# Plain float32 for the first product, and the raw weights' loads on ScalarE's list

### What is the reference?

```python
# conditioning, 128 sequences of 32 tokens
q_emb = relu(cond @ W3 + b3)
xc = (32 * x + x.sum(axis=1, keepdims=True)) * q_emb[:, None, :]
h = relu(xc @ W2 + b2)                                    # 4096 x 256
# router and shared part
scores = softmax(h @ gate_weight.T)                       # 64 columns
w_dense = top 6 of scores, zero elsewhere
flat = w_dense[:, inv_mapping]                            # 8 experts of 8 adapters
scalar = flat.sum(-1)
soft = softmax(where(flat == 0, -1e9, flat), axis=-1)
sh = (silu(h @ sh_gate.T) * (h @ sh_up.T)) @ sh_down.T
# one expert, with w = soft[:, e]; each W has low-rank adapters qa, qb
xe = h + w @ mask_up.T
out_e = lin_down(silu(lin_gate(xe, w)) * lin_up(xe, w), w)
# lin(v) = v @ W.T + scale * sum_k w_k * (v @ qa_k.T @ qb_k.T)
return x + sum_e scalar[:, e] * out_e + sh
```

### What was edited?

W2 and the conditioned input are no longer split: `h_products` multiplies them as plain float32, two matmuls for each output half in place of six, and the copies and subtractions that made their parts are gone (`condition_high`, `condition_low`, those of the first chunk, and W2's). W2 has a place of its own, so DVE's next `xc` waits for the product and no longer for the split. For experts 2 to 7 the raw weights and scales are loaded by three transfers that ScalarE issues at the end of its step 7 (`next_expert`), where SyncE issued them in steps 7 and 8. On POOL, a step's piece and the adapters' split come ahead of its two scale products, one step earlier than before in relation to them.

```diff
@@ -59,6 +59,7 @@
 
 SGW = 3 * 2 * P
 BW2, BSG, BSD = 0, KH * H, KH * H + KH * SGW
+RSG, RSD = 0, KH * SGW
 BOOT = BSD + 3 * H
 CONSTS = P + 3
 NEG = -1.0e9
@@ -136,27 +137,26 @@
         RA = sb("arena_r", 16 * CH + 2 * SPLITW, F32R)
         FA = sb("arena_f", 13 * CH)
         used = 2 * KH * CH + CH + 5 * TT * E + TT * (E + F) + TT * E + 2 * CH + TT * 8 + 2 * TT + 2 * TT * F + KH * CB
-        LEFT = 13 * CH - used - CH
-
-
-        (W2s, SGs, SDs, xcs, hSs, sfs) = carve(
-            RA, [2 * KH * H, 2 * KH * SGW, 2 * 3 * H, 2 * KH * CH, 3 * 2 * CH, 2 * CH])
-        W2s = W2s.rearrange("p (s k m) -> p s k m", s=2, k=KH)
+        LEFT = 13 * CH - used - CH - KH * H
+
+
+        (_, SGs, SDs, _, hSs, sfs) = carve(
+            RA, [2 * CH, 2 * KH * SGW, 2 * 3 * H, 4 * CH, 3 * 2 * CH, 2 * CH])
         SGs = SGs.rearrange("p (s k m) -> p s k m", s=2, k=KH)
         SDs = SDs.rearrange("p (s b m) -> p s b m", s=2, b=3)
-        xcs = xcs.rearrange("p (s k t) -> p s k t", s=2, k=KH)
         hSs = hSs.rearrange("p (b s t) -> p b s t", b=3, s=2)
         sfs = sfs.rearrange("p (s t) -> p s t", s=2)
-        (xc_, hf_, RLs, lg, ex, rep, wsel, z, st, wTs, sS, mS, top, sm, rs, gm, gs, vs, _, sTs) = carve(
+        (xc_, hf_, RLs, lg, ex, rep, wsel, z, st, wTs, sS, mS, top, sm, rs, gm, gs, vs, W2f, _, sTs) = carve(
             FA, [KH * CH, KH * CH, CH, TT * E, TT * E, TT * E, TT * E, TT * E, TT * (E + F), TT * E, CH, CH,
-                 TT * 8, TT, TT, TT * F, TT * F, KH * CB, LEFT, CH])
+                 TT * 8, TT, TT, TT * F, TT * F, KH * CB, KH * H, LEFT, CH])
         xc = xc_.rearrange("p (k t) -> p k t", k=KH)
         hf = hf_.rearrange("p (k t) -> p k t", k=KH)
         lg, ex, rep, wsel, z, st, top = (v.rearrange("p (j e) -> p j e", j=TT)
                                          for v in (lg, ex, rep, wsel, z, st, top))
         W3s, cTs, invs = sS[:, 0:H], sS[:, H:H + BATCH], z[:, 0, :].bitcast(I32)
         invf, invn = ex[:, 0, :], ex[:, 1, :]
-        SDraw = FA[:, used:used + 3 * H]
+        W2f = W2f.rearrange("p (k m) -> p k m", k=KH)
+        SGraw, SDraw = raw[:, RSG:RSD], raw[:, RSD:RSD + 3 * H]
 
         r2 = carve(RA, [CH] * 16 + [2 * SPLITW])
...
@@ -237,8 +236,8 @@
         def _(sp):
             sp.dma_start(y[:, :, 0:CH], xT[:, :, 0:CH]).then_inc(x_in, 16)
             sp.dma_start(W3s, W3).then_inc(q_in, 16)
-            sp.dma_start(raw[:, BW2:BSG], boot[:, BW2:BSG]).then_inc(w2_in, 16)
-            sp.dma_start(raw[:, BSG:BSD], boot[:, BSG:BSD]).then_inc(sg_in, 16)
+            sp.dma_start(W2f.rearrange("p k m -> p (k m)"), boot[:, BW2:BSG]).then_inc(w2_in, 16)
+            sp.dma_start(SGraw, boot[:, BSG:BSD]).then_inc(sg_in, 16)
             sp.dma_start(SDraw, boot[:, BSD:BOOT]).then_inc(sd_in, 16)
 
             def load_x(c):
@@ -250,18 +249,15 @@
 
             def load_split(e):
 
-                e = real(e)
                 sp.dma_start(raw[:, 0:SPLITW], raw_d[bass.ds(e * P, P), 0:SPLITW]).then_inc(raw_in, 16)
 
             def load_rest(e):
 
-                e = real(e)
                 sp.dma_start(raw[:, ADR:RAWW], raw_d[bass.ds(e * P, P), ADR:RAWW]).then_inc(raw_in, 16)
                 row = scale_d[bass.ds(e, 1), :]
                 sp.dma_start(scb[:, :], bass.AP(row.tensor, row.offset, [[0, P], [1, QW + H]])).then_inc(raw_in, 16)
 
-            sp.wait_ge(boot_hi, 3)
-            sp.wait_ge(w2_lo, 1)
+            sp.wait_ge(boot_hi, 2)
             sp.wait_ge(boot_lo, 2)
             load_split(0)
             load_rest(0)
@@ -345,12 +341,6 @@
                     load_gate_rows(nxt)
                 if t == 2:
                     sp.wait_ge(soft_out, 64 * NCH)
-                if t in (7, 15):
-                    with sp.If(more):
-                        next_split(cur.e + 2)
-                if t in (8, 16):
-                    with sp.If(more):
-                        next_rest(cur.e + 1)
             with sp.Fori(0, NCH // 2) as c:
                 for p in (0, 1):
                     sp.wait_ge(y_add[p], c + ((F - 1) * NCH // 2 + 1))
@@ -378,24 +368,21 @@
 
             def h_products(c):
 
-                pe.wait_ge(xc_hi, c + 1)
-                pe.wait_ge(xc_lo, c + 1)
+                pe.wait_ge(xc0_ok, c + 1)
+                pe.wait_ge(xc_ok, c + 1)
                 pe.wait_ge(hf_ok, c)
                 for m in range(KH):
                     ms = slice(m * P, (m + 1) * P)
-                    parts = [x for k in range(KH) for x in
-                             three(W2s[:, 0, k, ms], W2s[:, 1, k, ms], xcs[:, 0, k, :], xcs[:, 1, k, :])]
-                    product(PS[:, m, :], parts).then_inc(h_mm, 1)
+                    product(PS[:, m, :], [(W2f[:, k, ms], xc[:, k, :]) for k in range(KH)]).then_inc(h_mm, 1)
 
             def h_of(c):
                 return [[hs[:, s, k, bass.ds(c * CH, CH)] for k in range(KH)] for s in (0, 1)]
 
-            pe.wait_ge(boot_hi, 1)
-            pe.wait_ge(w2_lo, 1)
+            pe.wait_ge(w2_in, 16)
             h_products(0)
             pe.wait_ge(consts_in, 16 * 2)
             pe.wait_ge(onehot_ok, 1)
-            pe.wait_ge(boot_hi, 3)
+            pe.wait_ge(boot_hi, 2)
             pe.wait_ge(boot_lo, 2)
 
             def shared_up(c, b):
@@ -600,14 +587,6 @@
                 last = act.activation(q[:, m, :], PS[:, 2, m * BATCH:(m + 1) * BATCH], ACT.Relu, bias=b3s[:, m:m + 1])
             last.then_inc(q_ok, 1)
 
-            act.wait_ge(w2_in, 16)
-            copy(W2s[:, 0].rearrange("p k m -> p (k m)"), raw[:, BW2:BSG]).then_inc(boot_hi, 1)
-
-            def condition_high(c):
-                act.wait_ge(xc0_ok, c + 1)
-                act.wait_ge(xc_ok, c + 1)
-                act.wait_ge(h_mm, c * KH)
-                copy(xcs[:, 0], xc).then_inc(xc_hi, 1)
 
             def h_high(c):
 
@@ -621,12 +600,8 @@
                 copy(hs[:, 0, :, bass.ds(c * CH, CH)], hf).then_inc(h_hi, 1)
 
-            act.wait_ge(xc0_ok, 1)
-            copy(xcs[:, 0, 0], xc[:, 0]).then_inc(xc_hi0, 1)
-            act.wait_ge(xc_ok, 1)
-            copy(xcs[:, 0, 1], xc[:, 1]).then_inc(xc_hi, 1)
             act.wait_ge(sg_in, 16)
-            copy(SGs[:, 0].rearrange("p k m -> p (k m)"), raw[:, BSG:BSD]).then_inc(boot_hi, 1)
+            copy(SGs[:, 0].rearrange("p k m -> p (k m)"), SGraw).then_inc(boot_hi, 1)
             act.wait_ge(sd_in, 16)
             copy(SDs[:, 0].rearrange("p b m -> p (b m)"), SDraw).then_inc(boot_hi, 1)
             for m in range(KH):
...
@@ -685,8 +660,6 @@
                 act.wait_ge(rl_zero, 1)
                 copy(RLs[0:E // 2, :], PS[ROUTER, 4, :])
                 copy(RLs[E // 2:E, :], PS[ROUTER, 5, :]).then_inc(rl_cp, 1)
-                if not last:
-                    condition_high(c + 1)
                 shared_high(c, 0, first)
                 shared_silu(c, 1)
                 if last:
@@ -726,6 +699,19 @@
                 act.wait_ge(gC_mm[n.p], n.now)
                 act.wait_ge(mulC[1 - n.p], n.last)
                 act.activation(sC[TAILS, :], pC[0:TAIL, :], ACT.Silu).then_inc(silC[n.p], 1)
+
+            def next_expert(e):
+
+                act.wait_ge(piece_hi, e * PIECES)
+                act.wait_ge(piece_lo, e * PIECES)
+                act.wait_ge(g_mm, e)
+                act.wait_ge(adw_hi, e)
+                act.wait_ge(adw_lo, e)
+                e = real(e)
+                act.dma_start(raw[:, 0:SPLITW], raw_d[bass.ds(e * P, P), 0:SPLITW]).then_inc(raw_in, 16)
+                act.dma_start(raw[:, ADR:RAWW], raw_d[bass.ds(e * P, P), ADR:RAWW]).then_inc(raw_in, 16)
+                row = scale_d[bass.ds(e, 1), :]
+                act.dma_start(scb[:, :], bass.AP(row.tensor, row.offset, [[0, P], [1, QW + H]])).then_inc(raw_in, 16)
 
             for prev, cur, nxt, (t, _j), more in steps(act):
                 if prev is None:
@@ -767,6 +753,9 @@
                     copy(tail2[TAILS, :], f32(Rlo[cur.p][TAILS, :])).then_inc(tloC[cur.p], 1)
                 if prev is None:
                     g_high(1)
+                if t in (7, 15):
+                    with act.If(more):
+                        next_expert(cur.e + 2)
                 if t in (8, 16):
                     with act.If(more):
                         g_high(cur.e + 1)
@@ -786,8 +775,7 @@
 
                 xs = y[:, :, bass.ds(c * CH, CH)].rearrange("p k (b s) -> p k b s", s=SEQ)
                 dve.wait_ge(vsum_ok, c + 1)
-                dve.wait_ge(xc_hi, c)
-                dve.wait_ge(xc_lo, c)
+                dve.wait_ge(h_mm, c * KH)
                 for k in reversed(range(KH)):
                     last = dve.scalar_tensor_tensor(
                         xc[:, k, :].rearrange("p (b s) -> p b s", s=SEQ), xs[:, k], float(SEQ),
@@ -804,10 +792,6 @@
             condition_sums(0)
             condition_xsum(0)
             condition_q(0, 0, xc0_ok)
-            dve.wait_ge(xc_hi0, 1)
-            dve.tensor_tensor(xcs[:, 1, 0], xc[:, 0], f32(xcs[:, 0, 0]), sub)
```

(35 more changed lines are left out.)

### What does the profiler show before the change?

The page is one execution under the profiler, slowest core; times in us unless marked ns, Lnnn a source line. Parts: engine busy times, 40 slices in busy tenths (PEclk is TensorE's granted clock), DMA queues, the critical chain, the costliest instruction groups (busy, mean ns, idle before and its releaser), DMA issues.

```text
span 943.3 us, 14763 instructions
## 1 busy us (share of the span) xinstructions
PE 889.7 (94%) x3748; PEld 684.2 (73%) x3748; DVE 732.8 (78%) x1018; ACT 593.0 (63%) x940; POOL 392.6 (42%) x326
## 2 busy tenths in 40 slices
PE   4989899799999999999999999999999999999996
PEld 3767676567777777777777777777777777777774
DVE  6699987667877787778778877887788778878774
ACT  3667665576656666666666666666566666666663
POOL 4576675243434343444344433443344334432321
PEclk9999999999999999999999999999999999999998
DMA  6300011432233223322322232223222322222224
GB/s 214 107 23 23 23 40 29 159 85 68 71 109 93 68 70 111 93 69 73 106 92 69 73 110 88 74 70 110 86 71 71 109 90 74 70 67 69 73 91 150
DMA packets 39791, 78.77 MB, mean 84 GB/s; under 512 B 4640, under 2 KB 6048, under 8 KB 39776
## 3 DMA queue, kind: packets, MB, share of 16 engines
q1 hardware_dynamic: 39200, 78.43, 26.8%
q10 hardware_dynamic: 576, 0.17, 0.1%
HBM read 70.06 MB, written 8.52 MB: 83 GB/s over the span
## 4 chain that ended last, share of the span: by engine, by line
PE 29%; DVE 25%; issue 18%; ACT 12%; POOL 6%; DMA 5%; SPq 2%; DVEq 2%; POOLq 0%; ACTq 0%
PE ps L367 29%; ACT arena_r L583 7%; DVE arena_r L961 4%; DVE arena_f L991 3%; DVE arena_f L988 3%; DVE arena_f L1010 2%; DVE arena_f L1019 2%; DMA arena_r<-packed_scratch 2%; DVE arena_r L963 2%; DVE arena_f L955 2%; DMA scales<-in_scale 2%; POOL arena_r L1096 1%; ACT arena_f L583 1%; POOL arena_f L1137 1%; DVE y L969 1%
## 5 line engine op out<-in xcount | busy, mean ns | idle before, releaser
L583 ACT ACTIVATE arena_r<-arena_f 64x512 fp32r<-64x512 f32 (+4 forms) x490 | 311.2, 638 | 184.5 <-DVE arena_f L1010 97.7
L367 PE MATMUL ps<-h_split,arena_r 128*128 (+3 forms) x1056 | 275.9, 401 | 4.2 <-DVE h_split L827 2.4
L1137 POOL TENSOR_TENSOR arena_f<-arena_f 128x512 f32<-128x512 f32 x64 | 82.8, 1293 | 396.8 <-ACT arena_f L728 396.8
L367 PE MATMUL ps<-arena_r 128*128 128x512 f32 (+3 forms) x880 | 230.0, 399 | 9.7 <-DVE arena_r L810 5.2
L367 PEld LDWEIGHTS ps<-h_split,arena_r 128*128 128x128 f32 (+1 forms) x1056 | 196.4, 188 | 57.1 <-issue 7.4
L367 PE MATMUL ps<-h_split,W_even 128*128 (+3 forms) x768 | 202.6, 399 | 1.4 <-POOL W_even L1074 1.1
L367 PEld LDWEIGHTS ps<-arena_r 128*128 128x128 f32 (+3 forms) x880 | 163.4, 188 | 53.1 <-ACT arena_r L583 5.5
L367 PEld LDWEIGHTS ps<-h_split,W_even 128*128 128x128 f32 (+1 forms) x768 | 142.4, 186 | 40.5 <-issue 4.7
L367 PE MATMUL ps<-arena_r,W_even 128*128 128x512 f32 (+4 forms) x640 | 165.6, 395 | 3.2 <-DMA arena_r<-packed_scratch 3.2
L367 PEld LDWEIGHTS ps<-arena_r,W_even 128*128 128x128 f32 (+4 forms) x640 | 118.9, 186 | 34.3 <-issue 3.6
L1141 POOL TENSOR_TENSOR arena_f<-arena_f 128x512 f32<-128x512 f32 x64 | 112.9, 1763 | 41.7 <-ACT arena_f L758 41.7
(11 more groups left out here) (99 smaller groups left out, 847.7 us busy)
## 6 DMA issues: line engine op xcount, KB each, us to landing
arena_f<-soft_scratch SPq DMA_DIRECT2D x128, 256.0 KB, 3.4
arena_r<-packed_scratch SPq DMA_DIRECT2D x192, 48.0 KB
arena_f<-soft_scratch SPq DMA_DIRECT2D x64, 128.0 KB
raw<-in_raw SPq DMA_DIRECT2D x8, 996.0 KB, 5.5
y<-in_xT SPq DMA_DIRECT2D x8, 512.0 KB, 4.1
out_T<-y SPq DMA_DIRECT2D x8, 512.0 KB, 3.7
packed_scratch<-arena_r SPq DMA_DIRECT2D x24, 128.0 KB
scales<-in_scale SPq DMA_DIRECT2D x8, 368.0 KB, 4.5
```

The costliest lines, as they stand in the source:

```text
L367: mm = pe.matmul(out, lhsT, rhs, start=first and n == 0, stop=last and n == len(parts) - 1)
L583: return act.activation(out, in_, ACT.Copy)
L1137: pool.tensor_tensor(sC, sC, scl[cur.p], ALU.mult).then_inc(scC[cur.p], 1)
```

### What were the times without the change?

| What | us |
|---|---|
| time, median of 3 (lowest, highest) | 947.73 (947.36, 948.15) |
| the profiled execution: time, span | 945.14, 943.3 |
| PE, PEld busy | 889.7, 684.2 |
| DVE, ACT, POOL busy | 732.8, 593.0, 392.6 |

### What happened to the run time?

Faster: a run takes 1.7% less time than it did.

The changed kernel takes 931.82 us (930.99 to 935.38) where the kernel before, beside it, took 947.94 us: a ratio of 0.983, 95% interval 0.980 to 0.986. The profiled execution took 932.51 us with a span of 930.7 us and a mean granted clock of 0.992, as before.

The account below looks back on a forecast made before the run. Stage one was held by the shared work of DVE and POOL, stage two by TensorE. Terms of -6 (stage one), -1.5 (start) and -6 (stage two) gave -13.5; with some waits moving, 936 us, within 929 to 943.

Parts of the forecast that it names:

- its three terms: Whole kernel: -6 us in stage one's iterations, -1.5 at the start, -6 in stage two.
- The product's price: Stage one: four plain float32 products, eight records, take about 3.3 + 0.4 us against 2.97 for twelve split matmuls: plus 0.8.
- The waits freed in stage one: Stage one: DVE's list ends some 1.8 us earlier, 1.55 us and about 0.5 us of waits go; net -1.0 in six iterations.
- the 1.55 us wait: Stage one, before the transposes: TensorE idles 1.55 us for DVE; claimed to go with POOL's pass and ScalarE's copy removed.
- The start: Before the first product: of TensorE's 5.2 us idle about 3 goes, the slower product gives half back: -1.5 us.
- Stage two, -6 us from the loads' move: Stage two: weight loads wait 7.3 us for packed rows, 3.6 for scales; ScalarE's own list frees both, 6 of 10.9 taken.
- SyncE's list was held up by the raw loads' waits: Stage two: one SyncE list holds raw loads, which wait for weight splits, ahead of the units' loads, once an expert.
- a weight load's wait is partly hidden: Stage two: a reason for taking only 6 of the 10.9 us of weight loads' waits.
- ScalarE pays for the issues: Stage two: three issues an expert on ScalarE, the other reason for taking only 6 of 10.9 us.
- ScalarE's wait: Stage two: splits done a unit earlier on POOL keep ScalarE from waiting; no separate size given.

### Why was the prediction right, and which parts of its sum were not?

**What set the outcome.** The largest part is stage one. It lost a POOL pass that stretched DVE's work, and with that part of the change alone the kernel took 938.0 us where the one before took 946.3 beside it: 8.3 us. By the traces, stage one with its start is 4.9 us shorter; where the rest lies is not known. Next comes POOL's order: in stage two POOL splits the next expert's weights one step earlier, and with that order put back the changed kernel took 936.7 us and not 931.8, 4.9 us. The move of the raw weights from SyncE's queue is the smallest part, 1.3 us between 938.0 and 936.7, and not clear of noise, since the runs overlap. The traces' periods give it more: an expert took 94.2 us before, 93.95 with stage one's change alone, 93.5 with the loads moved as well and 92.9 with all, which is 2.8 us in six experts for the loads and 3.7 for POOL's order. No run has POOL's new order without the moved loads.

**Forecast.** 936 us, faster; measured 931.8, inside the range of 929 to 943. Both stages gained, as forecast. That the sum of -13.5 us agrees with the traces' -12.6 is luck in part: its three terms were all too large, and one that was missing made up for most of it.

**The product's price, plus 0.8 us a chunk: right.** The forecast read it from the rows of another plain float32 product. TensorE's busy time of an iteration is 17.79 us with it, and 16.98 in a kernel that keeps the twelve split matmuls and lacks POOL's pass.

**The waits freed in stage one, about 2 us an iteration for a net -1.0: mis-sized.** An iteration fell by 0.8 us, and stage one by 3.9 where 6 was forecast. Taking POOL's pass away with the old product kept gives -2.55 us, more than the forecast; the float32 product then takes back 1.75, of which 0.8 is its own time. The forecast let the 1.55 us wait ahead of the transposes go entirely. It fell to 0.93, because DVE's multiplication still ran beside POOL's low half of `h`: 2.37 us, where it takes 0.42 when it starts before POOL. With POOL held back until that multiplication had ended, it took 0.43 us, yet the iteration stayed at 18.8 us: POOL's pass then stretched DVE's next operations, one from 1.28 to 2.89 us and one from 1.57 to 2.58, and TensorE waited 0.92 us for those. So the extra waits go with DVE's longer time beside POOL, 17.03 us busy in an iteration with the float32 product and 14.79 without; why that product brings the two side by side again stays open.

**The start, -1.5 us: -1.0.** TensorE idles 2.8 us ahead of its first product in place of 5.2, now for POOL's multiplication and not for the splits.

**Stage two, -6 us from the loads' move: the sum nearly held (-7.7), the step did not.** The move gave 1.3 to 2.8 us of the 6; POOL's order, which was no term, gave 3.7 to 4.9. The forecast said that SyncE's list was held up by the raw loads' waits. No such wait shows: before, the packed rows are issued 0.5 to 0.7 us after the raw weights, and are late all the same. With the same three transfers issued early from SyncE's list the kernel took 950.6 us. The rows were issued 3.1 us after the load ahead of them there, with three issues between, and 1.1 us after it in the changed kernel; they were used 6.9 us after their issue, where 5.4 us is enough in the changed kernel. The page "DMA: Bandwidth & Descriptors" of the Trainium skill, section "Queues, rings and completion order", says that SyncE and ScalarE each own a row of rings, that a ring is consumed in order, and that each DMA engine goes round the rows that have work. The run is in line with it, with 17.4 us of waits for packed rows when the raw weights share their queue and none when ScalarE issues them, but is no test of it: ScalarE also issues them at another moment, just after the rows have been used, and no run parts the queue from the moment.

**The freed waits mostly moved.** 7.3 + 3.6 = 10.9 us of the weight loads' waits for transfers went. In the kernel with the loads moved and POOL's order put back, their wait for DVE's low half of the activations is 20.9 us, where it was 14.6: 6.3 us came back there. The forecast took 6 of the 10.9, since a weight load's wait is partly hidden and ScalarE pays for the issues. The first reason is borne out: the matmuls' own waits for transfers were 5.1 us. But these came back as well, as their waits for DVE rose from 2.1 to 7.1. No run shows a cost of ScalarE's issuing.

**A term that was missing.** POOL's order was taken to matter only for ScalarE's wait. It frees TensorE itself: with the old order the matmuls wait 2.5 us in all for POOL's splits, the first weight load of an expert waits 0.80 us, and "issue" waits are 11.0 us in place of 5.5. The profile of before had that row too, 11.1 us in 31 waits, the longest 0.8, but it gives no releaser there; the matmul's own wait for POOL, beside it in the timeline, does.

### What carries over to other kernels?

Where DVE and POOL share the work, removing a POOL pass can be worth its whole time though POOL is not the busiest engine (2.55 us an iteration for a pass of 2.43), and anything that shifts the two against each other can take it back: compare one operation's duration alone and beside POOL before pricing a pass. Do not issue bulk loads just ahead of small, urgent ones in the same list and queue. When waits of a nearly full engine are removed, ask what its next wait is, and count only what that one leaves. When several parts are changed together, price each by a run that lacks it: a sum that fits can hide two errors.

### What did the runs show of the hardware that was not expected?

- A DVE multiplication of 128x256 takes 0.43 us alone and 2.37 us if POOL's 2.4 us pass started 0.3 us earlier; started 0.14 us ahead of it, 0.42. The page "SBUF — State Buffer" of the Trainium skill, section "Who interferes with whom", says that a DVE instruction with two SBUF inputs contends with a GpSimd instruction that reads SBUF, and that issue order decides who waits; these three numbers agree.
- Here a wait of 3 us cost more than 3 us. With the raw loads issued early on SyncE's queue, the granted clock of TensorE was 1.00 ahead of the wait for packed rows and 0.50 (1.2 of 2.4 GHz) behind it, for some 6 us in the expert shown and 3 to 4 us in the other five. An expert took 3.2 us more than in the changed kernel, although the weight loads' waits grew by less: 17.4 us for rows came and 8.9 us for DVE went (22.4 to 13.5), 1.4 us net for each of six experts. The lower clock is the likely rest; no run shows it apart. The columns are the stretch in us, its length, the busy us of PE, PEld, DVE, ACT and POOL with their instructions, the granted clock, the DMA share and GB/s:

```profile
360.00:364.00 4.00, 4.00 (x19) 3.24 (x18) 3.18 (x6) 1.62 (x4) 2.04 (x2) 1.00 0.83 284
364.00:368.40 4.40, 1.45 (x7) 0.84 (x5) 3.01 (x4) 1.69 (x3) 0.00 (x0) 0.90 0.83 245
368.40:371.00 2.60, 2.56 (x6) 2.05 (x7) 0.69 (x1) 0.45 (x1) 0.00 (x0) 0.50 0.09 32
371.00:374.00 3.00, 3.00 (x8) 2.17 (x8) 2.06 (x4) 2.03 (x4) 0.00 (x0) 0.50 0.00 0
```
